# Layer norm: row statistics and moments made in the preceding block

### What does this kernel compute?

```python
def _layernorm(x, axis=-1, eps=1e-05):
    m = jnp.mean(x, axis=axis, keepdims=True)
    v = jnp.var(x, axis=axis, keepdims=True)
    return (x - m) / jnp.sqrt(v + eps)
...
x = x + _L0_attn_ref(_layernorm(x, axis=-1), L0_attn_Wqkv, L0_attn_Wo)
x = x + _L0_xattn_ref(_layernorm(x, axis=-1), ctx_512, L0_xattn_Wq, ...)
x = x + _L0_ffn_ref(_layernorm(x, axis=-1), L0_ffn_router_w, ...)
```

### Which lines change?

Each block that completes rows of x now also makes their sums and moments, on VectorE, directly or a little after the addition. The layer-norm block starts with the root. The root's table is loaded by an explicit instruction at the end of ScalarE's work in the preceding block, and the one-column activation is gone. In self-attention, cross-attention and feature attention a batch is measured some steps after its addition; in the feed-forward the sums follow the next batch's addition, and all moments come at the end; in the context block the sums are made before each split, and all moments at the end. The last feed-forward has no norm behind it and measures nothing.

```diff
+    def row_sums(self, dve, b):
+        dve.bn_stats(self.ln_stats[:, b, :], self.x[:, b, :]).then_inc(self.ln_summed, 1)
+
+    def row_moments(self, dve, b):
+        dve.wait_ge(self.ln_summed, B * self.ln_calls + b + 1)
+        dve.bn_aggr(self.ln_mv[:, b, :], self.ln_stats[:, b, :]).then_inc(self.ln_var, 1)
...
 # layer_norm
-            with dve.Fori(0, B) as b:
-                dve.bn_stats(k.ln_stats[:, b, :], k.x[:, b, :]).then_inc(k.ln_summed, 1)
-            dve.wait_ge(k.ln_summed, sums + B)
-            for b in range(B):
-                dve.bn_aggr(k.ln_mv[:, b, :], k.ln_stats[:, b, :]).then_inc(k.ln_var, 1)
             dve.wait_ge(k.ln_std, n + 1)
...
-            act.activation(k.ln_warm[:, n:n + 1], k.eps[0:S, :], ACT.Sqrt)
             act.wait_ge(k.ln_var, B * (n + 1))
...
 # self_attention, cross_attention, feature_attention, feed_forward, context: at the end of ScalarE's work
+                act.preload_act_table(ACT.Sqrt)
...
 # self_attention, cross_attention and feature_attention
+                def measure(b):
+                    dve.wait_ge(sem["added"], b + 1)
+                    k.row_sums(dve, b)
+                    k.row_moments(dve, b)
...
 # self_attention
                     if s >= 3 and s % 2 == 1:
                         add((s - 3) // 2)
+                    if s >= 4 and s % 2 == 0:
+                        measure((s - 4) // 2)
+                measure(B - 1)
...
 # cross_attention
                         if s == OUTPUT + 2:
                             add_output(b - 1)
+                        if s == OUTPUT + 4:
+                            measure(b - 1)
...
                 add_output(B - 1)
+                measure(B - 1)
...
 # feature_attention
+                    if b >= 4:
+                        measure(b - 4)
                     if b >= 3:
                         add(b - 3)
+                measure(B - 1)
...
 # context
                 def split(i, j):
                     b = CTX_SLOTS * i + j
+                    k.row_sums(dve, b)
                     dve.wait_ge(high, b + 1)
...
+                for b in range(B):
+                    k.row_moments(dve, b)
...
 # feed_forward
                 dve.tensor_tensor(k.x[:, b, :], k.x[:, b, :], k.banks[0:S, 4 + b % 4, 0:D], ALU.add)\
                    .then_inc(s["added"], 1)
+                if normed_next and b >= 1:
+                    dve.wait_ge(s["added"], b)
+                    k.row_sums(dve, b - 1)
+            if normed_next:
+                dve.wait_ge(s["added"], B)
+                k.row_sums(dve, B - 1)
+                for b in range(B):
+                    k.row_moments(dve, b)
```

More of the change, by code:

```diff
@@ L118, in layer_norm @@
     k.ln_calls += 1
-    sums, norm, tr, cp = B * n, B * n, LN_SLOTS + B * n, LN_SLOTS + B * n
+    norm, tr, cp = B * n, LN_SLOTS + B * n, LN_SLOTS + B * n
     with nc.Block() as block:
@@ L1532, in first_loads, with feed_forward @@
         self.load(sp, 1, 1, False)
-def feed_forward(f, src):
+def feed_forward(f, src, normed_next=True):
     k, nc, s, tiles, experts, scales = f.k, f.k.nc, f.s, f.tiles, f.experts, f.scales
@@ L2107, in add, with measure @@
                        .then_inc(s["added"], 1)
+                def measure(b):
+                    dve.wait_ge(s["added"], b + 1)
+                    k.row_sums(dve, b)
+                    k.row_moments(dve, b)
                 dve.wait_ge(s["loaded"], 16 * 7)
@@ L2200, in mixture @@
                 router(k, name, experts, kind, top, f.first_loads)
-                feed_forward(f, k.xnT)
+                feed_forward(f, k.xnT, name != "L3_ffn")
         hadamard_down = nc.dram_tensor("L2_ffn_down", (FFN_TILES, P, D), F32).ap()
```

### What does the profiler show before the change?

The page is one execution under the profiler, slowest core; times in us unless marked ns, Lnnn a source line. Parts: engine busy times, 40 slices in busy tenths (PEclk is TensorE's granted clock), DMA queues, the critical chain, the costliest instruction groups (busy, mean ns, idle before and its releaser), DMA issues. The chain is left out here.

```text
span 2747.9 us, 44379 instructions
## 1 busy us (share of the span) xinstructions
PE 2365.3 (86%) x16006; PEld 1265.9 (46%) x16006; DVE 1679.0 (61%) x2431; ACT 1174.8 (43%) x2470; POOL 1322.0 (48%) x740
## 2 busy tenths in 40 slices
PE   2687999996999889799999598889799999772778
PEld 2454444453555456244445354446344445341444
DVE  5655656543666767766562566667766663458665
ACT  2346445453444434255455243433255455333443
POOL 4340778783000455388788000654288788024410
PEclk9977999997999889799999699989799999785779
DMA  2012000001221012000000121011000000101011
GB/s 69 16 48 61 1 1 2 1 1 34 63 61 42 19 50 61 1 1 1 2 1 1 45 60 54 17 58 61 7 1 2 1 1 1 43 25 24 13 35 47
DMA packets 70414, 71.09 MB, mean 26 GB/s; under 512 B 34134, under 2 KB 51634, under 8 KB 69782
## 3 DMA queue, kind: packets, MB, share of 16 engines
q1 hardware_dynamic: 70238, 68.73, 8.9%
HBM read 65.86 MB, written 2.69 MB: 25 GB/s over the span
## 5 line engine op out<-in xcount | busy, mean ns | idle before, releaser
L1151 POOL TENSOR_TENSOR L_xattn_total_w<-L_xattn_total_w,L_xattn_pr 128x800 f32<-128x800 f32 x432 | 812.7, 1881 | 63.6 <-POOL L_xattn_total_w L1151 1.3
L1277 ACT ACTIVATE L_xattn_pr<-banks 128x400 f32<-128x400 f32 x1056 | 474.9, 501 | 470.5 <-PE banks L1200 433.6
L1305 DVE TENSOR_REDUCE L_xattn_top<-banks 128x4 f32<-128x1928 f32 x210 | 442.2, 2106 | 354.1 <-PE banks L1164 354.1
L1211 PE MATMUL banks<-L_xattn_pr,kv_tok 128*64 128x400 f32 x2112 | 446.1, 501 | 0.1
L1200 PE MATMUL banks<-L_xattn_q_hh,kv_hl 128*64 128x400 f16 x2304 | 397.1, 339 | 0.0
L1200 PE MATMUL banks<-L_xattn_q_l,kv_h 128*64 128x400 f16 x2304 | 391.0, 334 | 0.0
L1200 PEld LDWEIGHTS banks<-L_xattn_q_hh,kv_hl 128*64 128x64 f16 x2304 | 129.1, 108 | 263.7 <-ACT L_xattn_pr L1277 162.1
L414 POOL MEMSET L_attn_v<- 100x4096 f32 x3 | 10.5, 3516 | 496.6 <-SPq L227 264.1
L1148 POOL TENSOR_TENSOR L_xattn_total_w<-L_xattn_pr 128x800 f32<-128x800 f32 x48 | 90.3, 1881 | 260.0 <-ACT L_xattn_pr L1277 259.9
L1561 PE MATMUL banks<-L_ffn_src_h,L_ffn_gu_h 128*128 128x400 f16 x584 | 196.8, 337 | 14.6 <-DVE L_ffn_src_l L1710 14.4
L1328 DVE RECIPROCAL banks<-banks 128x100 f32<-128x100 f32 x192 | 134.5, 749 | 108.6 <-PE banks L1225 108.6
(11 more groups left out here) (264 smaller groups left out, 4330.1 us busy)
## 6 DMA issues: line engine op xcount, KB each, us to landing
L_ffn_gu<-in_L_ffn_gu SPq DMA_DIRECT2D x73, 256.0 KB, 2.6
L_xattn_raw<-in_L_xattn_raw SPq DMA_DIRECT2D x32, 384.0 KB, 3.0
L_ffn_dn<-in_L_ffn_dn SPq DMA_DIRECT2D x65, 128.0 KB, 2.0
L_xattn_raw<-in_L_xattn_raw SPq DMA_DIRECT2D x16, 288.0 KB, 2.8
L_xattn_rkr<-in_L_xattn_rkr SPq DMA_DIRECT2D x48, 64.0 KB, 3.0
ctx_raw<-in_ctx SPq DMA_DIRECT2D x8, 352.0 KB
L_xattn_kct<-in_L_xattn_kct SPq DMA_DIRECT2D x16, 96.0 KB, 2.7
L_attn_wo<-in_L_attn_wo SPq DMA_DIRECT2D x4, 256.0 KB, 4.2
```

The lines of the kernel that those rows point to most:

```text
L1151: ins = pool.tensor_tensor(to, to, weights_of(u), ALU.add)
L1211: ins = pe.matmul(k.banks[DL * c:DL * (c + 1), PV, 0:NT], k.kv_tok[:, b, t, :], weights[:, c * NT:(c + 1) * NT], start=t == 0, stop=t == L ...
L1277: act.activation(weights_of(u)[0:m, c * NT:(c + 1) * NT], k.banks[0:m, c, 0:NT], ACT.Exp)\
L1305: dve.tensor_reduce(top3[:, 4 * p:4 * p + n], k.banks[:, TOPS:TOPS + n, 0:TOP], X, ALU.max)\
```

### How long did it take before?

| what | value |
|---|---|
| median of 3 executions | 2743.22 us (2740.05 to 2747.15) |
| the profiled execution's own time | 2749.7 us |
| span of the profile | 2747.9 us |
| TensorE busy | 2365.3 us (86%) |
| VectorE busy | 1679.0 us (61%) |
| ScalarE busy | 1174.8 us (43%) |
| GpSimd busy | 1322.0 us (48%) |
| mean granted TensorE clock | 0.908 |

### What happened to the run time?

The kernel now needs 1.0% less time.

The changed kernel takes 2714.84 us (median of 4 executions, 2713.15 to 2718.74), the kernel before 2744.05 us beside it: a ratio of 0.9896, 95% interval 0.9879 to 0.9914, or 29 us less. The profiled execution took 2718.74 us, with a span of 2717.0 us.

A forecast was written before the change was run, and what follows sets the result against it. It took the twelve norms, where nothing overlaps, as the place of gain: 12.6 + 4.2 + 3.5 + 1.5 + 1 = 23 us, less some 4 us in cross-attention, from 2744.05 us. It predicted 2724 us, range 2712 to 2738.

The forecast's parts named there:

- the price at the norm's start: At each layer norm: the root could start 4.9 us earlier, less 0.7 us for the last batch, where other measurements are hidden.
- behind the context block the work is hidden: At the norm after the context block: the sums fall into waits and only the moments stay, gaining 4.2 us.
- The forecast's way to the other side: All blocks: 96 unhidden measurements cost 67 us against 59 removed, about 2752 us; slower by over 0.3% had chance 0.05.
- the table load is hidden already and moving it is worth little: At the norm's start: the root's table load ends at 2636.55, before the root starts at 2640.20, so moving it gains little.
- about 4 us were taken back: Inside cross-attention: moved work delays VectorE's answers where TensorE at times waits for maxima, costing some 4 us.
- 12.6 less 4 forecast: Three norms behind cross-attention: 4.2 us gained each, 12.6 in all, less some 4 us for delayed VectorE answers.
- the feed-forward's tail: At the feed-forward's end: eight sums (3.9 us) and eight moments (0.64) join seven adds; three norms gain about 0.4 us each.
- VectorE bounds self-attention: Inside self-attention VectorE runs back to back: about five of eight measurements delay it 3.4 us, leaving 0.9 us gained each.

### Why was the prediction right, and where its sizes were off?

The kernel went from 2744.05 to 2714.84 us; 2724 us were forecast, in a range of 2712 to 2738 us.

Main cause: the layer norm's root no longer waits. Each norm is a block in which no other work overlaps, and the root started some 5.2 us after the last addition to x; now it starts 1.0 to 1.5 us after it (behind feature attention, where another small block stands between, 6.8 in place of 11.1 us). Over twelve norms this took 49.9 us off the profile, and 19 us came back in the other parts. That the whole gain needs both parts of the change was shown on the chip: with the sums and moments moved but the table load left in the norm, the kernel took 2734.7 us; with the table moved alone, 2746.8 us against 2745.2 us of the kernel before.

Point by point:

- Right: the price at the norm's start. The forecast was 4.9 us less the last batch's 0.7 us, 4.2 us each; measured 4.2 to 4.6 us, and 3.7 us behind the feed-forwards, where eight sets of moments (0.62 us) stand at the end.
- Right: behind the context block the work is hidden; forecast 4.2 us, measured 4.3 us.
- The forecast's way to the other side, that no measurement is hidden and 96 of them at 0.7 us cost 67 us, did not come: the other parts grew by 19 us in sum.
- Wrong in its words: "the table load is hidden already and moving it is worth little". It is hidden only while the moments are late. With the moments ready, the load back in the norm made the roots start 16.7 us later and the kernel some 20 us slower. The sum itself let the root start where the load had started, so it needed the move that it called worth little.
- Mis-sized: about 4 us were taken back for work that would delay VectorE's answers in cross-attention. No such delay showed. TensorE stood idle 40.1 us before the matmuls that feed the maxima (40.8 us before), and in the first of the three blocks the last 362.7 us up to the last addition held 4.1 us of moved work on VectorE and the same 354.5 us of TensorE as before. The three blocks were even 3.4 us shorter in sum, 16.1 us net against 12.6 less 4 forecast. That is the largest miss. The 3.4 us are not of the forecast's mechanism: 2.5 us of them were won in the first block ahead of any moved work, where the matmuls ran at a mean granted clock of 0.73 in place of 0.71.
- Mis-sized: the feed-forward's tail. Eight sums at 0.49 us and the moments were to use up nearly all of the gain, leaving 0.4 us each. A sum there costs 0.33 us, since the 0.49 us of the norm held the loop's own cost: with only that loop written out, eight sums took 2.71 in place of 3.88 us. The three blocks grew by 1.9 to 2.3 us and 4.7 us were gained, not 1.
- Right in mechanism, too dear in size: VectorE bounds self-attention. Five measurements of 0.7 us were to cost 3.4 us; each set the next maximum back by 0.51 us, and VectorE's stretch from the block's first maximum to its last reciprocal grew by 2.2 to 2.6 us. With these five measured after VectorE's last reciprocal, the stretch was as long as before in three of four blocks.
- Not in the forecast at all: where TensorE's lower clock falls. In the first self-attention's tail, from VectorE's last reciprocal to the last addition, the same matmuls took 9.7 us at a granted clock of 0.50 after the change, and 5.6 us at 1.00 before. The last self-attention had the reverse, 9.5 us of tail at 0.64 before and 6.0 us at 1.00 after. This is the larger part of why the four blocks changed by +5.2, +4.5, +3.0 and -0.9 us, though each got the same work; the stretch ahead of the first maximum changed too, by -1.0, +1.0, +1.3 and -0.1 us, in the second and third block with the clock (0.80 to 0.73 and 0.87 to 0.79), in the first at 1.00 in both and unexplained. Over the four tails the profiles nearly cancel (+0.6 us). The forecast had no reason to count on that: single tails went either way by over 3 us.

Open in part: why the loop over the sums, written out in the norm with nothing moved, started the roots 18.3 us earlier in its profile and gave 6.5 us in the median. In the profile 5.8 us came back in the other parts, which leaves 12.4 us. The other 6 us are the choice of executions: the profiled one of the kernel before took 4.5 us more than its median of 2745.2 us, that of the written-out loop 1.5 us less than its median of 2738.7 us. Its shortest execution (2724.9 us) had a mean granted clock of 0.912, its longest (2746.5 us) 0.904, so the clock goes with it; what sets the clock was not tried.

### What carries over to other kernels?

Where nothing overlaps a short chain, its length is paid in full: move what needs only the finished rows to where they are finished, if the engine waits there, and look for the next thing that the freed step will wait for, here the table load, which was worth nothing alone and about 20 us beside the other part. Before moving a loop of short instructions write it out and time it, since its price where it stands may not be the instructions' price. A few us gained in VectorE's path of a block may be lost or doubled in its end by TensorE's clock, so read the granted clock of both stretches before explaining such a difference.

### What did the runs show of the hardware?

- In the loop, two sums of 100 rows by 256 started 495 ns apart (mean of 84); written out, 329 ns, with one taking 0.43 us from start to end in the loop and 0.41 us written out. The loop cost 166 ns a round. The Trainium skill, "Advanced Engine Details and Errata", section "Control Flow Timing", gives about 51 ns for a branch and about 108 ns for a compare with branch. The trace of the kernel before has one compare with branch a round, of 56 ns (median of 96), which is half of that, and three register operations of 40, 40 and 91 ns; most of them lie beside the running sum, so how the 166 ns divide stays open.
- The granted TensorE clock has two levels here, 1.00 (2.4 GHz) and 0.50 (1.2 GHz), and the stretch at the lower one moves when the work ahead of it moves. Writing out a loop in the norms alone brought it into the tail of the first self-attention, whose window then had a mean clock of 0.57 in place of 1.00 and took 9.90 us in place of 6.57 us. The Trainium skill, "TensorE: Matmul & The Clock Gate", section "Part 1: The HAM clock gate", says that this clock follows how busy the array was, and names the same two levels; the traces agree on the levels, and do not show what let it fall there. In the changed kernel it fell at 161.98 us, in an idle time of TensorE of 0.83 us (161.42 to 162.25).
